# Attention vectors read from a PSUM bank instead of an SBUF tile in a four-layer graph network

### Which function is being tuned?

```python
out_i = softplus(concat([x[i], edge_attr], -1) @ W).reshape(-1, HEADS, DIM)
out_j = softplus(concat([x[j], edge_attr], -1) @ W).reshape(-1, HEADS, DIM)
alpha = softplus((concat([out_i, out_j], -1) * att).sum(-1))
# alpha is then normalised over all edges and passed through a softmax by node i
msg = out_j * alpha[:, :, None]
out = segment_sum(msg, i).mean(1) + bias
```

### What does the change do?

One more PSUM tile, one bank of 128x512 numbers, is allocated for the stage. Ahead of the loop VectorE copies both attention vectors into it from the SBUF tile `att_b`. The two products of each chunk then read the vector from PSUM; their other operand and their result stay in SBUF.

```diff
             ps_logit = ps_in(c, "logit", [K * HEADS, P])
+            ps_att = ps_in(c, "att", [P, 2, HEADS * D])
             a_const = sem_in(c, "a_const")
+            a_spread = sem_in(c, "a_spread")
...
                         dve.wait_ge(a_soft[q], m + 1)
                         v.tensor_tensor(both[s][:, q, :, :], to,
-                                        att_b[:, q, :].rearrange("p (o e) -> p o e", o=1).to_broadcast([P, K, HEADS * D]),
+                                        ps_att[:, q, :].rearrange("p (o e) -> p o e", o=1).to_broadcast([P, K, HEADS * D]),
                                         ALU.mult).then_inc(a_att[q], 1)
...
                 dve.wait_ge(a_const, 48)
+                v.tensor_copy(ps_att[:, :, :], att_b[:, :, :]).then_inc(a_spread, 1)
+                dve.wait_ge(a_spread, 1)
                 pipeline(dve, CHUNKS, [(rows, 0), (choose(0), 1), (choose(1), 3), (logit_of, 4), (side, 2)], GS)
```

### What does the profiler show before the change?

How to read it: one execution, slowest core, us unless ns; L and a number is a source line. 1 busy time by engine, 2 the same in 40 slices (tenths; PEclk the granted TensorE clock), 3 DMA queues, 4 the chain that set the end, 5 groups by cost and what they waited for, 6 DMA issues and landing times. The chain is left out here.

```text
span 5896.8 us, 73285 instructions
## 1 busy us (share of the span) xinstructions
PE 3118.4 (53%) x12695; PEld 2692.3 (46%) x12696; DVE 2607.7 (44%) x6893; ACT 2604.6 (44%) x6375; POOL 3825.1 (65%) x3793
## 2 busy tenths in 40 slices
PE   1204444444444337876783233232699678856874
PEld 0103333333333227766672222222698567855764
DVE  8883555555555455658861111111233881101210
ACT  0033333333333337766681000000598448855873
POOL 0087777777777339977776777777200777776776
PEclk9956767667677655555555555555555895555555
DMA  0041222222222126643331111111121552212321
GB/s 4 14 164 48 62 58 58 61 58 58 62 58 58 60 83 200 200 155 114 111 95 42 38 39 38 39 38 36 51 68 62 171 182 63 58 42 69 98 72 35
DMA packets 263453, 445.34 MB, mean 76 GB/s; under 512 B 69832, under 2 KB 74256, under 8 KB 263312
## 3 DMA queue, kind: packets, MB, share of 16 engines
q1 hardware_dynamic: 148848, 289.30, 14.1%
q0 software_dynamic: 114464, 154.75, 11.8%
HBM read 261.87 MB, written 181.90 MB: 75 GB/s over the span
## 5 line engine op out<-in xcount | busy, mean ns | idle before, releaser
L1482 PE MATMUL ps_ring_hop<-sb_rows_hop,sb_hot_hop 128*128 x3136 | 715.7, 422 | 298.8 <-POOLq L1415 199.8
L1482 PEld LDWEIGHTS ps_ring_hop<-sb_rows_hop,sb_hot_hop 128*128 128x128 f32 x3136 | 679.9, 329 | 335.8 <-issue 335.8
L970 PE MATMUL ps_in_side<-sb_eye,sb_cat 128*128 128x128 f32 x392 | 106.4, 427 | 860.9 <-DMA sb_cat<-h,sb_by_src 860.9
L1432 ACT ACTIVATE sb_dist_hop<-sb_lane,sb_near_key 128x128 f32<-128x128 f32 x1568 | 494.4, 385 | 31.1 <-PEq L1303 23.2
L944 POOL DMA_INDIRECT sb_hd<-h,sb_ends_row x392 | 419.1, 1069 | 119.5 <-issue 119.5
L1815 PE MATMUL ps_g<-sb_hs,sb_eye 128*128 128x256 f32 x196 | 116.8, 700 | 717.6 <-POOLq L1790 717.6
L970 PEld LDWEIGHTS ps_in_side<-sb_eye,sb_cat 128*128 128x128 f32 x392 | 70.0, 216 | 900.2 <-issue 900.2
L1798 POOL DMA_INDIRECT sb_hs<-h,sb_by_src x392 | 379.0, 967 | 146.9 <-DMA sb_hs<-h,sb_by_src 49.4
L932 POOL DMA_INDIRECT sb_cat<-in_rec_dram,sb_by_src x392 | 392.1, 1000 | 123.5 <-issue 123.5
L1419 POOL DMA_INDIRECT sb_rows_hop<-hop,sb_by_dst x392 | 369.7, 943 | 156.8 <-DMA sb_rows_hop<-hop,sb_by_dst 84.7
L1419 POOL DMA_INDIRECT sb_rows_mean<-h,sb_by_dst x392 | 371.5, 948 | 145.7 <-DMA sb_rows_mean<-h,sb_by_dst 77.4
(11 more groups left out here) (305 smaller groups left out, 8248.4 us busy)
## 6 DMA issues: line engine op xcount, KB each, us to landing
sp_j<-sb_soft SPq DMA_DIRECT2D x98, 512.0 KB, 2.7
sb_sj<-sp_j POOLq DMA_DIRECT2D x98, 512.0 KB, 3.8
sb_xi_first<-in_x_dram SPq DMA_DIRECT2D x49, 256.0 KB, 2.7
h<-sb_hn_first SPq DMA_DIRECT2D x49, 256.0 KB, 2.0
sb_ob_msg<-in_x_dram SPq DMA_DIRECT2D x49, 256.0 KB, 4.6
x<-sb_ob_msg SPq DMA_DIRECT2D x49, 256.0 KB, 2.2
h<-sb_x_hn_msg SPq DMA_DIRECT2D x49, 256.0 KB, 3.0
sb_x_in_mean<-x SPq DMA_DIRECT2D x49, 256.0 KB, 3.4
```

What stands on the lines that cost most here:

```text
L970: ins = nc.tensor.transpose(ps_in_side[0][:, k * P:(k + 1) * P], cat[s][:, k, 0:2 * D], eye[:, :])
L1432: ins = nc.scalar.activation(dist[s % 2][:, k, :], lane[:, :], ACT.Abs, bias=near_key[side][:, bass.ds(g * 4 + k, 1)])
L1482: nc.tensor.matmul(slots[:, bass.ds(slot, width)], hot[2 * s + k // 4][:, k % 4, :], flat[:, bass.ds(of, width)], start=False, stop=False, ...
```

### What were the times without the change?

| what | value |
|---|---|
| median of 3 runs | 5895.47 us (5892.21 to 5898.64) |
| profiled execution | 5898.57 us, span 5896.8 us |
| GpSimd busy | 3825.1 us, 65% of the span |
| TensorE busy | 3118.4 us, 53% |
| VectorE busy | 2607.7 us, 44% |
| ScalarE busy | 2604.6 us, 44% |
| from 1100 to 1500 us: GpSimd, VectorE, TensorE, ScalarE busy | 307.58, 208.35, 185.90, 142.03 us |
| indirect DMAs for the other end: first and last start | 471.3 and 1986.8 us |

### Did it help?

Change in run time: -1.3%.

The kernel after the change took 5818.72 us (median of 7 runs, 5813.32 to 5840.9), against 5898.55 us for the kernel before (8 runs, 5892.21 to 5899.55). The ratio is 0.9869, with a 95% interval of 0.9856 to 0.9882. That is 79.8 us less.

The account below looks back on a forecast made before the run. GpSimd's indirect DMAs were taken to bound the first layer's edge stage. Stretches of 49.4, 22.3 and 8.2 us made 79.9 us, cut to about 77 us gained, giving 5818 us, between 5810 and 5836 us.

Parts of the forecast that it names:

- the one step that missed: First layer's edge stage: a little off the 79.9 us for small two-SBUF row-number products that stay, leaving about 77 us.
- GpSimd bounds the stage: First layer's edge stage: GpSimd issues twelve indirect DMAs per chunk, idle only 0.30 us of issue before each; lengthening them lengthens the span.
- The cause: First layer's edge stage: a product with both operands in SBUF holds GpSimd's access until it ends; 1.47 against 0.94 us.
- VectorE gains nothing: The chunk's products on VectorE take about the same time with either kind of operand: 1.23 us against 1.22 us.
- The copy is hidden: The new copy into PSUM runs once before the loop, an estimated microsecond or less, hidden behind the first gathers.
- The sum: First layer's three groups of 392 gathers fall to a 943 ns mean: 49.4, 22.3 and 8.2 us, together 79.9 us.

### Why was the prediction right, and the one step that missed?

The forecast was 5818 us, with a range of 5810 to 5836 us; 5818.72 us was measured.

The stage is the edge stage of the first layer. A gather is one of its 1176 indirect DMAs, which GpSimd issues. The product is VectorE's multiplication by the attention vector (line 1057 before, line 1059 after), and the clamp is the instruction ahead of it (lines 1054 and 1056). The stretch of a gather is what it takes beyond 0.94 us.

- **GpSimd bounds the stage.** It was said that GpSimd issues twelve gathers per chunk without waiting for anything, so that whatever lengthens them lengthens the span. The idle time ahead of the three groups of gathers is the same before and after (123.5, 119.5 and 119.5 us, all issue). GpSimd lost 79.2 us of busy time there, the last gathers start 79.3 us earlier, and the kernel is 79.8 us faster. The rest of the program, after the last gather's start, takes 3910.0 and 3909.9 us. Right.
- **The cause.** It was said, from the durations of two gathers, that a product with both operands in SBUF holds a gather back until it ends, and that one with an operand in PSUM does not. The main cause of the 79.8 us is this: a VectorE instruction with two SBUF inputs lengthens an indirect DMA that GpSimd starts while it runs, by what is then left of it less about 0.12 us. In the trace of before, 158 gathers that started inside a product carried 79.8 us of stretch, while none of the 308 that started inside the clamp or the sum by head, which have at most one SBUF input, was stretched. With the attention vectors read from PSUM that stretch is 0.3 us. With the first of the two products of a chunk on PSUM and the second on SBUF, the kernel took 5856.72 us, and the second alone stretched 67 gathers by 36.5 us. With the bank filled but the products reading the SBUF tile again, the kernel took 5897.4 us, as before. With the products left on PSUM and the clamp given a second SBUF input instead, it took 5896.64 us: nearly the whole gain is gone, and 157 of the stretched gathers started inside the clamp. Right.
- **VectorE gains nothing.** It was said that the product itself takes 1.23 us from either place. Its mean is 1221 ns after, against 1225 and 1227 ns for the two products before. Right, and the few ns have no effect, as VectorE waits 373.1 us in all for ScalarE ahead of the second clamp.
- **The copy is hidden.** It was put at a microsecond or less beneath the first gathers; it took 0.695 us, and the first product starts at 463.8 us against 463.9 us. Right.
- **The sum.** Three groups of 392 gathers brought down to a mean of 943 ns were to give 79.9 us; 79.8 us were measured. But the forecast took 3 us off again, because the small products of two SBUF tiles that compute the row numbers stay. That step missed: the gathers' means fell to 944, 944 and 943 ns, and only one of the 1176 is over 1.0 us long in the trace after. No gather starts inside one of those small products there, nor in the trace of before, so nothing of the stretch was theirs. What a small product costs a gather that does meet it is not shown; they last 0.16 us, and less the 0.12 us found above that would be 0.04 us at most, an estimate. That the forecast time agrees so closely is luck: it took 77 us, 3 us too little, off the earlier median of 5895.47 us, which was 3 us too low, as more runs put the kernel before at 5898.55 us.

The Trainium skill, page "SBUF — State Buffer", section "Who interferes with whom", says that a VectorE instruction with two SBUF inputs contends with a GpSimd instruction that reads SBUF, since its second input comes through the read interface that the two engines share. The trace agrees: the indirect DMAs here read their row numbers from an SBUF tile, and 158 of the 171 that started inside such a product were stretched. The same section tells of a probe in which `tensor_tensor` did not stall DMAs, and gives as an inferred reason that it takes only the read interface, while descriptor generation needs the write interface. For the indirect DMAs of this kernel the measurement decides otherwise: they lost 79.8 us to `tensor_tensor`.

### What carries over to other kernels?

Where GpSimd issues indirect DMAs on the path that sets the time, compare the mean of DMA_INDIRECT with its median or with that of a quieter stage; if it is higher, look for VectorE instructions with two SBUF inputs running when the long ones start. A constant operand that fits a free PSUM bank takes the contention away at no cost to VectorE: here one copy of 0.695 us for 79.8 us. What counts is the number of gathers that start inside such instructions, and how much of them is then left.

The relation-gated layer of this same kernel still has the case. Of two groups of 392 gathers there, one has a mean of 943 ns and the other one of 967 ns:

```profile
L1798 POOL DMA_INDIRECT sb_hs<-h,sb_by_src x392 | 379.0, 967 | 146.9 <-DMA sb_hs<-h,sb_by_src 49.4 <-DMA sb_kept<-h,sb_by_src 40.0 <-issue 30.0
...
L1798 POOL DMA_INDIRECT sb_kept<-h,sb_by_src x392 | 369.8, 943 | 130.3 <-issue 62.7 <-DMA sb_kept<-h,sb_by_src 41.7 <-DMA sb_hs<-h,sb_by_src 25.9
```

In the trace of before, 84 gathers start while VectorE runs nothing but its product of 128x256 at line 1844, which has two SBUF inputs and takes 0.42 us; 72 of them are stretched, by 7.4 us in all. GpSimd also waits for landings there, so whether that time could be gained is not shown. Two SBUF inputs are not the only form to look for: all 12 gathers that start inside the TENSOR_SCALAR of 128x512 at line 1696, which reads one SBUF tile and writes to it, are stretched too, by 1.1 us in all.

### What did the runs show of the hardware that was not expected?

- The hold goes both ways, but is very short on GpSimd's side. A gather that starts 0.05 us or more behind a product waits until that is nearly over, up to 1.05 us. A product that starts 0.02 us or more after a gather runs in 1.22 to 1.24 us, with 163 such cases. Where a gather starts up to 0.04 us behind a product, it is the product that waits: it ends 1.25 to 1.26 us after the gather's start in all four such cases of the trace of before. With the clamp given two SBUF inputs the same holds of the clamp in all six cases; the shortest delay at which a gather was held is 0.051 us before and 0.055 us there. The Trainium skill, page "SBUF — State Buffer", section "SBUF: two separate sides", says that whichever of the two starts first gets the shared ports for its whole instruction. In these traces that holds for VectorE's product; GpSimd's DMA_INDIRECT of 0.94 us holds them for about 0.03 us by the estimate above.
- The cost depends on how the loop falls into step. With only the second product of a chunk left on SBUF, that product stretched gathers by 36.5 us, where it had been 29.9 us with both on SBUF. And with the clamp given the second SBUF input the stretch came to 79.2 us, where the starts of the gathers in the trace after had promised 102.6 us: every stretch moves the gathers that follow, and only 60 of the 99 that then began inside a second clamp were stretched.
